# Graph attention on one core: one tile of every fourth group taken from resident columns by ScalarE

## What was changed

Instead of five whole groups, the last tile of every fourth group (groups 12, 16, ... 192, that is 46 tiles) is picked from the columns of x; the other three tiles of these groups are gathered. ScalarE picks all of the columns, 32 a group, over four groups to a tile. A round reads 32 node numbers with one load, turns them all into addresses ahead of the copies, and then copies; it stands between the copy of the features and the exponentials. VectorE picks no columns, and makes the transposed one-hot in one comparison; ScalarE's two steps for it go. The two product halves of a tile are copied out of PSUM over two groups. The gathers of x rows in the first stage take 9 groups, and GpSimd reads which path to take ahead of the last of them.

```diff
-EARLY = 8
+EARLY = 9
-COLS_ACT, COLS_DVE = 8, 8
-LOCALS, LOCAL_FIRST, LOCAL_SETTLE, LOCAL_LEAD = 5, 8, 6, 10
-LOCAL_ROUNDS = GROUP // (COLS_ACT + COLS_DVE)
-PRODUCTS_AT = [LOCAL_FIRST + (i + 1) * LOCAL_ROUNDS + LOCAL_SETTLE for i in range(LOCALS)]
+COLS = 32
+PICK_ROUNDS = P // COLS
+LOCAL_T = GROUP_TILES - 1
+PICK_FIRST, LOCAL_SETTLE, LOCAL_LEAD, STAGED = 2, 3, 3, 8
+LOCALS = (GROUPS - 2 - PICK_FIRST - PICK_ROUNDS - LOCAL_SETTLE - LOCAL_LEAD) // PICK_ROUNDS + 1
+PRODUCTS_AT = [PICK_FIRST + (i + 1) * PICK_ROUNDS + LOCAL_SETTLE for i in range(LOCALS)]
 LOCAL = [at + LOCAL_LEAD for at in PRODUCTS_AT]
...
+        def columns_of(local, first):
+            nodes = nc.values_load_multi_w_load_instructions(
+                src_row[local:local + 1, first:first + COLS], engines=[mybir.EngineType.Activation], min_val=0,
+                max_val=N_NODES - 1, skip_runtime_bounds_check_because=NODES)[1]
+            columns = [x_t[:, bass.ds(node, 1)] for node in nodes]
+            for column in columns:
+                nc.scalar.lower_ap(column)
+            return columns
...
             pool.wait_ge(l_src_early, 16)
-            for group in range(EARLY):
...
+            gather_early(range(EARLY - 1))
+            path = path_of(pool)
+            gather_early(range(EARLY - 1, EARLY))
             pool.wait_ge(l_src, 16)
...
-                    if group in LOCAL:
-                        continue
                     slot = group % KV_RING
                     if group >= KV_RING:
                         pool.wait_ge(e_msg, group - KV_RING + 1)
-                    for t in range(tiles_of(group)):
+                    for t in range(gathered_tiles(group)):
...
+            def copy_columns(group, picked):
+                local, round_ = pick_round(group)
                 if local is None:
                     return
...
+                if local >= STAGED and round_ == 0:
+                    act.wait_ge(n_kv, 2 * (local - STAGED + 1))
+                for i, column in enumerate(picked):
+                    last = nc.scalar.copy(staged(local, round_ * COLS + i), column)
+                last.then_inc(c_cols, 1)
...
                 for group in range(GROUPS + ADDED - TURNED):
-                    if group + TURNED + 2 < GROUPS:
-                        make_pick_t(group + TURNED + 2)
                     if group + TURNED + 1 < GROUPS:
                         copy_features(group + TURNED + 1)
+                    copy_columns(group, columns(group))
                     if group < GROUPS:
                         exponentials(group)
-                    copy_columns(group)
...
+            def make_pick_t(group):
+                n, slot = tiles_of(group) * P, group % REL_RING
+                dve.wait_ge(e_rel[slot], 16 * (group // REL_RING + 1))
+                if group >= 3:
+                    dve.wait_ge(e_q, group - 2)
+                nc.vector.tensor_scalar(pick_t[0:WINDOW, group % 3, 0:n], rel_bc[:, slot, 0:n], part_f[0:WINDOW, :],
+                                        None, ALU.is_equal).then_inc(e_pt, 1)
```

More of the change, by code:

```diff
@@ L35 @@
 U32 = mybir.dt.uint32
+U16 = mybir.dt.uint16
 ALU = mybir.AluOpType
@@ L104, in gathered_before, with gathered_tiles, pick_round @@
 def gathered_before(group):
-    return GROUP_TILES * (group - sum(g < group for g in LOCAL))
-def local_round(group):
-    local, round_ = divmod(group - LOCAL_FIRST, LOCAL_ROUNDS)
+    return GROUP_TILES * group - sum(g < group for g in LOCAL)
+def gathered_tiles(group):
+    return tiles_of(group) - (group in LOCAL)
+def pick_round(group):
+    local, round_ = divmod(group - PICK_FIRST, PICK_ROUNDS)
     return (local, round_) if 0 <= local < LOCALS else (None, None)
 def product_at(group):
-    return [(i, *divmod(group - at, 2)) for i, at in enumerate(PRODUCTS_AT) if 0 <= group - at < 2 * GROUP_TILES]
+    return [(i, group - at) for i, at in enumerate(PRODUCTS_AT) if 0 <= group - at < 2]
 def edges_in(tile):
@@ L165, in build @@
                for step in range(STREAMED_STEPS + 1))
-    assert LOCALS * (COLS_ACT + COLS_DVE) * LOCAL_ROUNDS == LOCALS * GROUP and EARLY <= LOCAL_FIRST
-    assert LOCAL_SETTLE >= TURNED + 2 and max(LOCAL) < GROUPS - 1 and min(LOCAL) >= KV_RING
-    assert LOCAL_LEAD + ADDED < KV_RING and LOCAL_LEAD > 2 * GROUP_TILES and LOCAL_SETTLE + 2 * GROUP_TILES < LOCAL_ROUNDS
+    assert PICK_ROUNDS * COLS == P and STAGED * P == 2 * GROUP
+    assert LOCAL_SETTLE >= TURNED + 1 and LOCAL_LEAD >= 2 and PICK_ROUNDS >= 2 and LOCAL_LEAD + ADDED < KV_RING
+    assert EARLY <= min(LOCAL) and max(LOCAL) < GROUPS - 1
+    assert STAGED * PICK_ROUNDS > 2 * PICK_ROUNDS + LOCAL_SETTLE + 2 * TURNED
     assert EA_RING == REL_RING == QWIN_RING and WINDOW <= P
@@ L197, in build @@
         part_i = sb("part_i", [P, 1], I32)
-        neg_part = sb("neg_part", [P, 1], F32)
+        part_f = sb("part_f", [P, 1], F32)
         ident = sb("ident", [P, P], F32)
@@ L208, in build @@
         early_t = sb("early_t", [DIM + 1, 2, GROUP], F32)
-        src_row = sb("src_row", [LOCALS, GROUP], I32)
+        src_row = sb("src_row", [LOCALS, P], U16)
         node_stage = sb("node_stage", [P, RING_TILES, KVQ], F32)
@@ L249, in build @@
         q_win = sb("q_win", [P, QWIN_RING, DIM], F32)
-        distance = sb("distance", [WINDOW, 2, GROUP], BF16)
         pick_t = sb("pick_t", [P, 3, GROUP], F32)
@@ L297, in build @@
         l_src_row = sem("l_src_row")
-        c_cols_act = sem("c_cols_act")
-        c_cols_dve = sem("c_cols_dve")
+        c_cols = sem("c_cols")
         n_kv = sem("n_kv")
@@ L329, in build @@
         e_qwin = [sem(f"e_qwin{i}") for i in range(QWIN_RING)]
-        e_dist = sem("e_dist")
         e_pt = sem("e_pt")
@@ L398, in bases_of, with staged @@
                 skip_runtime_bounds_check_because=IN_RANGE)[1]
[L400 to L403, removed]
+        def columns_of(local, first):
[6 more added lines that the diff above has]
+            return columns
+        def staged(local, first):
+            at = (local % STAGED) * P + first
+            return early_t[:].rearrange("p b e -> p (b e)")[:, at:at + 1]
         def all_tables_stored(eng):
@@ L501, in windowed @@
                         if group >= EA_RING:
-                            sp.wait_ge(e_dist, group - REL_RING + 1)
+                            sp.wait_ge(e_pt, group - REL_RING + 1)
                             load_rows(group)
@@ L535, in general @@
                 all_stored()
-            by_path(sp, path, windowed, general)
+            with sp.If(path == GENERAL):
+                general()
+            with sp.Else():
+                with sp.If(path == WINDOWED):
+                    windowed(False)
+                with sp.Else():
+                    windowed(True)
         @block.gpsimd
@@ L559, in room_for, with gather_early @@
                     pool.wait_ge(*landed(gathered - IN_FLIGHT))
+            def gather_early(groups):
+                for group in groups:
+                    for t in range(GROUP_TILES):
+                        room_for(group * GROUP_TILES + t)
+                        gather(kv[:, group, t, 0:DIM], x_rows, group, t, landing_of(group, t))
             pool.wait_ge(l_src_early, 16)
-            for group in range(EARLY):
-                for t in range(GROUP_TILES):
-                    room_for(group * GROUP_TILES + t)
-                    gather(kv[:, group, t, 0:DIM], x_rows, group, t, landing_of(group, t))
+            gather_early(range(EARLY - 1))
+            path = path_of(pool)
+            gather_early(range(EARLY - 1, EARLY))
             pool.wait_ge(l_src, 16)
-            all_tables_stored(pool)
-            path = path_of(pool)
             def windowed(streamed):
+                all_tables_stored(pool)
                 for group in range(EARLY, GROUPS):
-                    if group in LOCAL:
-                        continue
                     slot = group % KV_RING
@@ L632, in _, with columns @@
             path = path_of(act)
-            def copy_columns(group):
-                local, round_ = local_round(group)
+            def columns(group):
+                local, round_ = pick_round(group)
+                if local is None:
+                    return []
+                return columns_of(local, round_ * COLS)
+            def copy_columns(group, picked):
+                local, round_ = pick_round(group)
                 if local is None:
                     return
[L639 to L658, removed]
+                if local >= STAGED and round_ == 0:
[3 more added lines that the diff above has]
+                last.then_inc(c_cols, 1)
             def copy_features(group):
@@ L698, in windowed @@
                 act.wait_ge(l_src_row, 16)
-                make_pick_t(0)
                 for group in range(TURNED + 1):
-                    make_pick_t(group + 1)
                     copy_features(group)
                 for group in range(GROUPS + ADDED - TURNED):
```

(36 more changed lines are left out.)

## The computation

```python
Q_h = (x @ Wq + bq).reshape(N, H, D)
K_h = (x @ Wk + bk).reshape(N, H, D)
V_h = (x @ Wv + bv).reshape(N, H, D)
E = (edge_attr @ We + be).reshape(-1, H, D)
src = K_h[src_idx]
dest = Q_h[dst_idx]
score = src * dest / jnp.sqrt(D) * E
score = jnp.exp(jnp.clip(score.sum(-1, keepdims=True), -5.0, 5.0))
msg = V_h[src_idx] * score
wV = jax.ops.segment_sum(msg, dst_idx, num_segments=N)
Z = jax.ops.segment_sum(score, dst_idx, num_segments=N)
h_out = wV / (Z + 1e-06)
x = _layernorm(x + h_out.reshape(N, 96), axis=-1)
```

## Baseline

| | |
|---|---|
| device time | 982.37 us |
| the profiled execution's own time / its span | 983.0 us / 981.2 us |
| busy: PE, DVE, ACT, POOL | 74%, 77%, 60%, 74% of the span |
| chain that ended last: POOL, issue, DMA, DVE | 44%, 28%, 13%, 11% |
| line of the gathers from the K and V table (L552) | 730 instructions, 691.4 us busy, 213.3 us idle before them put down to issue |
| columns picked by ScalarE (L643) and by VectorE (L950) | 1280 each, 136.2 us and 153.5 us busy |
| the two steps of the transposed one-hot on ScalarE (L654, L657) | 139.9 us and 123.2 us busy |

### One profiled run, no edit

One profiled execution on the slowest core, in us unless ns is written; L12 is line 12 of the kernel. 1 busy time (PEld: TensorE's weight loads), 2 busy tenths in 40 slices (PEclk: granted clock), 3 DMA queues, 4 the chain that ended last, 5 costly groups with the idle time before them and its releaser, 6 DMA issues.

```text
span 981.2 us, 19068 instructions
## 1 busy us (share of the span) xinstructions
PE 728.3 (74%) x3455; PEld 409.7 (42%) x3455; DVE 755.0 (77%) x2903; ACT 586.9 (60%) x2374; POOL 724.3 (74%) x770
## 2 busy tenths in 40 slices
PE   5989878877777767767777777867877777787753
PEld 4745444443334433434433444434443434443433
DVE  4549999987778877779878778878887987565765
ACT  3566777765557665557655655756656665544522
POOL 6677777777777777777777777777777777777772
PEclk9999999999999899997998888998889997989885
DMA  9987566555555555555654555654555565565431
GB/s 230 318 228 205 162 157 159 157 155 145 141 143 153 142 151 150 143 141 136 173 141 131 154 148 144 171 152 134 153 148 144 161 163 137 147 164 150 120 81 47
DMA packets 123535, 151.61 MB, mean 155 GB/s; under 512 B 57490, under 2 KB 91476, under 8 KB 123406
## 3 DMA queue, kind: packets, MB, share of 16 engines
q0 software_dynamic: 36048, 73.31, 29.3%
q1 hardware_dynamic: 87088, 76.15, 27.5%
q10 hardware_dynamic: 272, 0.86, 0.3%
HBM read 140.25 MB, written 9.98 MB: 153 GB/s over the span
## 4 chain that ended last, share of the span: by engine, by line
POOL 44%; issue 28%; DMA 13%; DVE 11%; DVEq 1%; SPq 1%; PE 1%; ACT 0%; POOLq 0%
POOL kv L552 44%; DMA kv<-kv_table,src_idx 10%; DVE ps_last L839 2%; DVE node_stage L806 2%; DVE kq L832 2%; DVE early_t L950 1%; DMA q_table<-node_stage 1%; DVE node_stage L853 1%; DVEq L401 1%; DMA w_all<-biases_in 1%; DVE stats L902 0%; DVE acc_t L868 0%; SPq L445 0%; DVE node_stage L898 0%; SPq L444 0%
## 5 line engine op out<-in xcount | busy, mean ns | idle before, releaser
L552 POOL DMA_INDIRECT kv<-kv_table,src_idx x730 | 691.4, 947 | 226.1 <-issue 213.3
L668 ACT ACTIVATE ps_last<-clipped 128x32 f32<-128x32 f32 x196 | 39.4, 201 | 287.7 <-DVE clipped L846 282.3
L1109 PE MATMUL ps_eq<-ea,w_all 128*96 128x512 f32 (+1 forms) x262 | 147.6, 647 | 73.2 <-DVE qe_t L814 71.6
L950 DVE COPY early_t<-x_t 97x1 f32 x1280 | 153.5, 154 | 50.8 <-issue 50.8
L1116 PE MATMUL ps_eq<-pick_t,q_win 128*96 128x512 f32 (+1 forms) x262 | 154.3, 674 | 35.2 <-ACT e_t L663 32.0
L643 ACT COPY early_t<-x_t 97x1 f32 x1280 | 136.2, 187 | 52.6 <-issue 52.6
L654 ACT ACTIVATE distance<-rel_bc,neg_part 80x512 bf16<-80x512 bf16 x196 | 139.9, 714 | 0.8 <-issue 0.8
L657 ACT ACTIVATE pick_t<-distance 80x512 f32<-80x512 bf16 x196 | 123.2, 629 | 6.2
L1151 PE MATMUL ps_qe_seg<-node_stage 128*104 128x80 f32 x784 | 95.1, 268 | 33.6 <-DVE node_stage L889 17.4
L1151 PE MATMUL ps_last<-node_stage 128*104 128x80 f32 x780 | 93.8, 266 | 29.1 <-DVE acc_t L868 21.3
L839 DVE TENSOR_REDUCE ps_last<-kq 128x32 f32<-128x384 f32 x196 | 107.3, 548 | 0.1
(11 more groups left out here) (97 smaller groups left out, 775.4 us busy)
## 6 DMA issues: line engine op xcount, KB each, us to landing
ea<-ea_t_in SPq DMA_DIRECT2D x196, 192.0 KB
rel_bc<-rel_rows_dram SPq DMA_DIRECT2D x196, 80.0 KB
kv<-kv_table,src_idx POOLq DMA_INDIRECT x730
q_win<-q_table SPq DMA_DIRECT2D x196, 30.0 KB
kv_table<-node_stage SPq DMA_DIRECT2D x5, 576.0 KB, 5.6
x_t<-x_t_in SPq DMA_DIRECT2D x5, 480.0 KB, 13.1
node_stage<-x_rows_in SPq DMA_DIRECT2D x11, 192.0 KB, 3.7
out<-node_stage SPq DMA_DIRECT2D x11, 192.0 KB
```

What stands on the lines that cost most here:

```text
L552: pool.indirect_dma_start(rows[0:n, :], None, table, bass.IndirectOffsetOnAxis(ap=src_idx[0:n, tile:tile + 1], axis=0)).then_inc(semaphore ...
L950: last = nc.vector.tensor_copy(early_t[:, local % 2, first + i:first + i + 1], x_t[:, bass.ds(node, 1)])
L1109: nc.tensor.matmul(ps_eq[2 * group % 3][0:DIM, 0:n], w_e, ea[:, slot, 0:n], start=True, stop=True).then_inc(e_e, 1)
```

## Timing with the edit

Change in run time: +107.9%.

The changed kernel takes 2041.7 us (median, 2039.69 to 2045.25), against 982.15 us for the kernel before in the same comparison: a ratio of 2.079 (95% interval 2.077 to 2.082). It is more than twice as slow.

A forecast was written before the change was run, and what follows sets the result against it. The prediction took GpSimd's gather issue rate as the bound: 54 + 699 x 1.252 = 929 us for the last gather, span end near 947 us, measured time 1 to 2 us above, so 949 us, range 943 to 1000 us.

The forecast's parts named there:

- ScalarE keeping up: ScalarE's round in the main loop: 3.9 to 4.5 us a group, just below the 4.7 us that gathers allow.
- the load of 0.55 us hides behind the feature copy of 0.56 us: ScalarE's round: the load of node numbers adds no time, leaving 1.2 us for 32 address operations.
- Without an address operation between them I expect 56 to 75 ns: ScalarE's column copies: 56 to 75 ns each instead of 93 ns, hence 1.8 to 2.4 us for 32.
- strongest way to the other side: ScalarE: copies stay at 93 ns, address operations add 1.2 us; 5.0 us a group, near 1025 us; slower 0.28.
- The other terms: GpSimd: 700 table gathers, 1.252 us apart, 54 to 929 us, 18 us tail; VectorE: comparison at most 0.68 us.

## Afterwards

### Why the prediction was wrong

The prediction was 949 us, range 943 to 1000; measured were 2041.7 us. It read rightly that the rate of the gathers bounds the kernel before, and made its forecast hang on ScalarE keeping up. ScalarE did not keep up: one term of its round was mis-sized by a factor of more than twelve.

**The step that failed: "the load of 0.55 us hides behind the feature copy of 0.56 us".** The main cause of the doubling is this load of node numbers into ScalarE's registers. The 0.55 us was the row of a load of 8 numbers of 32 bits; the change loads 32 numbers of 16 bits, and that took 6.89 us a round, 184 times. About 1.5 us of each load did hide, behind the last copies, the exponentials and the feature copy; the rest stood open, as idle time of ScalarE. With the numbers put back to 32 bits and nothing else changed, the load took 1.98 us and the kernel 1133.25 us: keeping the numbers packed in 16 bits costs 908 us. Splitting the 16-bit load into four of 8 changed nothing for the better (7.04 us of loads a round, 2087.28 us in one run), so it is not the length of the load. Even at 32 bits the term was wrong, as each register beyond the first 8 cost about 60 ns. The trace of the kernel before could have given that price, from VectorE's loads of 4 and of 8 numbers:

```profile
L396 DVEq TENSOR_LOAD <-base_i x49: 342/346/358, 75.4 to 965.8; - x49
...
L401 DVEq TENSOR_LOAD <-src_row x160: 591/596/687, 83.5 to 827.3; - x160
```

These differ by 62 ns a register, (596 - 346) / 4. The price of 16-bit numbers stood in no row of that trace; the prediction took the price of a load of 8 for one of 32, and that of 32-bit numbers for 16-bit ones, without a reason.

**"Without an address operation between them I expect 56 to 75 ns" a copy: wrong.** In the kernel after, 32 copies with no operation between them take 3.06 us, (3.06 - 0.187) / 31 = 93 ns each, the same as the eight of before with an operation between each. So the engine sets the pace of the copies, as the prediction's strongest way to the other side had it (93 ns a copy, 5.0 us a group, a time near 1025 us). That way still let the load hide entirely, and so it too was far short. Moving the address operations ahead put 11 fused ones over 1.1 us into the open, near the 1.2 us that the prediction gave them. It bought little else: with 32-bit numbers the kernel took 1083.27 us with each operation before its copy and 1133.25 us with all of them ahead.

**The other terms were close.** With the loads and address operations of all rounds but the first left out, the kernel took 948.69 us: the 700 gathers from the table began 1.259 us apart between 51.16 and 931.37 us, where 1.252 us apart between 54 and 929 us were forecast. That 948.69 us fall on the forecast 949 us is in part luck: the gathers began 2.8 us earlier than forecast, took some 5 us longer from the first to the last, and the tail behind them was 946.6 - 931.4 = 15.2 us instead of 18, and these nearly cancel. ScalarE's round then held its feature copy, 3.0 us of copies and the exponentials, and ScalarE waited 136.7 us for VectorE, VectorE 31.3 us for ScalarE. VectorE's comparison took 643 ns (mean, kernel after), within the 0.68 us allowed for it. The trade of gathers for columns was sound; the way to get the column numbers into registers was not.

In sum, the 2041.7 - 948.7 = 1093 us that separate the kernel from what was forecast are register work on ScalarE: 908 us from the 16-bit numbers, and 185 us from what a load of 32 registers and its address operations cost a round at 32 bits. Raising ScalarE's round to 10.5 us, over the 4.7 us that the gathers leave, made ScalarE the bound; GpSimd then waited for ring slots (1057.9 us), and fewer gathers could bring nothing.

Not tried: whether 16-bit numbers that each lie on a 4-byte boundary load faster, which would tell the type from the packing. Why a register costs 214 ns from packed 16-bit numbers and 60 ns from 32-bit ones stays open.

### What to carry to other kernels

A load into registers is not counted as busy time of any engine. In the table of waits of the changed kernel it showed only as "issue" before the instruction that uses it; its length is in the rows of the load's own line. When a change alters its count or its type, cost it per register and per type, from a row of the same kind, before letting it hide behind anything. Keep numbers that are read into registers in 32 bits unless a row shows that a narrower type costs no more; here packed 16-bit numbers cost over three times as much a register. When work moves to an engine that has idle time, sum its whole round, register work included, against the period of the bound it must stay under.

### What the runs showed of the hardware

A load into ScalarE's registers cost about 60 ns a register from 32-bit numbers in SBUF (548 ns for 8, 1979 ns for 32), and 214 ns from packed 16-bit numbers (1761 ns for 8, 6890 ns for 32).

Copies of one column began 93 ns apart on ScalarE, whether or not an address operation of 37 ns stood before each one. With an operation before each, some rounds had a pause besides, such as one of 0.17 us; its cause is not shown.

With the address operations ahead of the copies, ScalarE's next load began while ten of its instructions had not started (seven copies, two exponentials and the feature copy). The Trainium skill gives ScalarE a queue of 8 instructions on this chip, on the page "Advanced Engine Details and Errata", section "Engine Queue Depths"; the trace shows ten, two more than that, and no run here shows why. In the kernel with 32-bit numbers and the address operations ahead, the load began at 505.2 us and the feature copy ended at 506.17 + 0.56 = 506.73 us, so 1.5 us of each such load were hidden; with an operation in front of every copy only three instructions had not started, and it was 503.45 + 0.56 - 503.2 = 0.8 us.
